# Last expert stage: gate moved ahead of the second product, expert outputs summed in PSUM, tokens in two halves

### Which function is being tuned?

```python
def _L3_ffn_ref(x, Wr, Wg, Wu, Wd, Sg, Su, Sd):
    ...
    shared = jax.nn.silu(xf @ Sg) * (xf @ Su) @ Sd
    probs = jax.nn.softmax(xf @ Wr, axis=-1)
    topk_p, topk_i = jax.lax.top_k(probs, K)
    ...
    cw = jnp.zeros((T, n_exp), x.dtype).at[jnp.arange(T)[:, None], topk_i].add(topk_p)

    def step(acc, ew):
        wg, wu, wd, c = ew
        y = jax.nn.silu(xf @ wg) * (xf @ wu) @ wd
        return (acc + y * c[:, None], None)
    routed, _ = jax.lax.scan(step, jnp.zeros_like(xf), (Wg, Wu, Wd, cw.T))
    return (routed + shared).reshape(b, s, d)
x = x + _L3_ffn_ref(_layernorm(x, axis=-1), ...)
```

### Which lines change?

A new function, `experts_glu`, takes the last stage over from `experts_sum`. VectorE multiplies the gate onto the 128 inner features of a block, before they are split, instead of onto the 256 output features. The second products of all 18 experts are accumulated in the same PSUM banks, and VectorE adds each bank to the residual once, at the end. Four banks hold the outputs of two blocks only, so the tokens go through in two halves of two blocks, every expert is visited twice, and its weights are loaded and split at each visit.

```diff
-def experts_sum(core, kind, x, acc, gate_rows, experts, tiles, w1, w2, b1=None, b2=None, hidden=None, final=None):
+def experts_sum(core, kind, x, acc, gate_rows, experts, tiles, w1, w2, b1=None, b2=None, hidden=None):
...
-            if final is not None:
-                for t in range(NB):
-                    sp.wait_ge(added, START + 4 + ((experts - 1) * NB + t + 1) * KC)
-                    sp.dma_start(chunks(final)[:, :, blk(t)], acc[:, :, blk(t)]).then_inc(stored, 16)
-                sp.wait_ge(stored, START + 16 * NB)
...
+def experts_glu(core, x, acc, gate_rows, experts, tiles, w1, w2, final):
+    nc = core.nc
+    HALF, BLOCKS = 2, NB // 2
+    STEPS = experts * BLOCKS
+    with ExitStack() as mem:
+        def sb(name, shape, dt=F32):
+            return mem.enter_context(nc.sbuf_tensor(f"{name}_{core.turn}", shape, dt))
+        x_high, x_low = x
+        w_in, w_high, w_low = tiles
+        gate = [sb(f"gate_{j}", [P, BLOCKS * BLK]) for j in range(2)]
+        unit, h, act_g = (sb(n, [P, 2, BLK]) for n in ("unit", "h", "act_g"))
+        h_high, h_low = (sb(f"h_{part}", [P, 2, BLK], F32R) for part in ("high", "low"))
...
+        banks = core.banks8
+        VISITS = HALF * experts
+        def visits(eng, step):
+            for half in range(HALF):
+                for e in range(2):
+                    step(half, e, e, e == 0, False)
+                with eng.Fori(1, experts // 2 - 1) as r:
+                    for j in range(2):
+                        step(half, 2 * r + j, j, False, False)
+                for e in range(experts - 2, experts):
+                    step(half, e, e % 2, False, e == experts - 1)
+        def following(half, e, j, t, last):
+            if t + 1 < BLOCKS:
+                return half, e, j, t + 1
+            if last:
+                return (half + 1, 0, 0, 0) if half + 1 < HALF else None
+            return half, e + 1, 1 - j, 0
+        def visit(half, e):
+            return half * experts + e
+        def at_step(half, e, t):
+            return visit(half, e) * BLOCKS + t
+        def x_block(half, t):
+            return blk(half * BLOCKS + t)
+        @block.sync
+        def _(sp):
+            def fetch_weights(e):
+                for tile, d in zip(w_in, (w1, w2)):
+                    sp.dma_start(tile[:, :, :], d[e, :, :].rearrange("(k p) m -> p k m", p=P)).then_inc(w_loaded, 16)
+            def fetch_gate(half, e, j):
+                at = slice(half * BLOCKS * BLK, (half + 1) * BLOCKS * BLK)
+                sp.dma_start(gate[j][:, :], gate_rows[bass.ds(e, 1), at].broadcast_to([P, BLOCKS * BLK]))\
+                  .then_inc(gate_in[j], 16)
+            def ahead(half, e, j):
+                n = visit(half, e)
+                sp.wait_ge(w_lows, START + 2 * (n + 2))
+                sp.sem_inc(passed, 1)
+                fetch_weights_of(half, e, 2)
+                sp.wait_ge(h_ready, START + (n + 1) * BLOCKS)
+                sp.sem_inc(passed, 1)
+                fetch_gate_of(half, e, j, 2)
...
+            def store(half):
+                for t in range(BLOCKS):
+                    sp.wait_ge(added, START + KC * (half * BLOCKS + t + 1))
+                    sp.dma_start(chunks(final)[:, :, x_block(half, t)], acc[:, :, x_block(half, t)]).then_inc(stored, 16)
+            for j in range(2):
+                fetch_gate(0, j, j)
+            fetch_weights(1)
+            for half in range(HALF):
+                for e in range(2):
+                    ahead(half, e, e)
+                    if half and e:
+                        store(half - 1)
+                with sp.Fori(1, experts // 2 - 1) as r:
+                    for j in range(2):
+                        ahead(half, 2 * r + j, j)
+                if half + 1 < HALF:
+                    for e in range(experts - 2, experts):
+                        ahead(half, e, e % 2)
+            store(HALF - 1)
+            sp.wait_ge(stored, START + 16 * NB)
+        @block.tensor
+        def _(pe):
+            def first(half, e, j, t):
+                n = at_step(half, e, t)
+                pe.wait_ge(w_lows, START + 2 * (visit(half, e) + 1))
+                if not isinstance(n, int) or n >= 2:
+                    pe.wait_ge(unit_ready, START + n - 1)
+                xs = [(x_high[:, k, x_block(half, t)], x_low[:, k, x_block(half, t)]) for k in range(KC)]
+                for m in range(2):
+                    cols = slice(m * P, (m + 1) * P)
+                    split_products(pe, banks[:, 2 * t + m, :],
+                                   [(w_high[j][0][:, k, cols], w_low[j][0][:, k, cols]) for k in range(KC)], xs)\
+                        .then_inc(pair_made, 1)
+            def second(half, e, j, t, begin, end):
+                n = at_step(half, e, t)
+                pe.wait_ge(h_lows, START + n + 1)
+                if begin and half:
+                    pe.wait_ge(added, START + KC * ((half - 1) * BLOCKS + t + 1))
+                for m in range(KC):
+                    cols = slice(m * P, (m + 1) * P)
+                    w, low, high_h, low_h = w_high[j][1][:, 0, cols], w_low[j][1][:, 0, cols], h_high[:, t, :], h_low[:, t, :]
+                    to = banks[:, 4 + 2 * t + m, :]
+                    pe.matmul(to, w, high_h, start=begin, stop=False)
+                    pe.matmul(to, w, low_h, start=False, stop=False)
+                    ins = pe.matmul(to, low, high_h, start=False, stop=end)
+                ins.then_inc(y_made, 1)
+            def step(half, e, j, begin, end):
+                for t in range(BLOCKS):
+                    more = following(half, e, j, t, end)
+                    if more:
+                        first(*more)
+                    second(half, e, j, t, begin, end)
+            first(0, 0, 0, 0)
+            visits(pe, step)
+        @block.scalar
+        def _(act):
+            def weights_high(half, e, j):
+                n = visit(half, e)
+                act.wait_ge(w_loaded, START + n * 32)
+                if not isinstance(n, int) or n >= 2:
+                    act.wait_ge(y_made, START + (n - 1) * BLOCKS)
+                for high, whole in zip(w_high[j], w_in):
+                    nc.scalar.copy(high[:, :, :], whole[:, :, :]).then_inc(w_highs, 1)
+            def step(half, e, j, begin, end):
+                for t in range(BLOCKS):
+                    n = at_step(half, e, t)
+                    act.wait_ge(pair_made, START + 2 * n + 1)
+                    if not isinstance(n, int) or n >= 2:
+                        act.wait_ge(unit_ready, START + n - 1)
+                    nc.scalar.activation(act_g[:, t, :], banks[:, 2 * t, :], ACT.Silu).then_inc(silu_ready, 1)
+                    act.wait_ge(h_ready, START + n + 1)
+                    if not isinstance(n, int) or n >= 2:
+                        act.wait_ge(y_made, START + n - 1)
+                    nc.scalar.copy(h_high[:, t, :], h[:, t, :]).then_inc(h_highs, 1)
+                    if t == 0 and not end:
+                        weights_high(half, e + 1, 1 - j)
+                    elif t == 0 and half + 1 < HALF:
+                        weights_high(half + 1, 0, 0)
+            act.sem_inc(w_highs, 2)
+            visits(act, step)
+        @block.vector
+        def _(dve):
+            def weights_low(half, e, j):
+                n = visit(half, e)
+                for i in range(2):
+                    dve.wait_ge(w_highs, START + 2 * n + i + 1)
+                    low_part(nc, w_low[j][i][:, :, :], w_in[i][:, :, :], w_high[j][i][:, :, :]).then_inc(w_lows, 1)
+            def hidden(half, e, j, t):
+                n = at_step(half, e, t)
+                dve.wait_ge(silu_ready, START + n + 1)
+                dve.wait_ge(pair_made, START + 2 * n + 2)
+                nc.vector.tensor_tensor(unit[:, t, :], act_g[:, t, :], banks[:, 2 * t + 1, :], ALU.mult)\
+                  .then_inc(unit_ready, 1)
+                dve.wait_ge(unit_ready, START + n + 1)
+                dve.wait_ge(gate_in[j], gates_of(half, e, j))
+                nc.vector.tensor_tensor(h[:, t, :], unit[:, t, :], gate[j][:, blk(t)], ALU.mult).then_inc(h_ready, 1)
+                dve.wait_ge(h_highs, START + n + 1)
+                if not isinstance(n, int) or n >= 2:
+                    dve.wait_ge(y_made, START + n - 1)
+                low_part(nc, h_low[:, t, :], h[:, t, :], h_high[:, t, :]).then_inc(h_lows, 1)
+            def gates_of(half, e, j):
+                return START + (visit(half, e) - j) * 8 + 16
+            def outputs(half, t):
+                dve.wait_ge(y_made, START + (half + 1) * STEPS - BLOCKS + t + 1)
+                for m in range(KC):
+                    at = acc[:, m, x_block(half, t)]
+                    nc.vector.tensor_tensor(at, banks[:, 4 + 2 * t + m, :], at, ALU.add).then_inc(added, 1)
+            def step(half, e, j, begin, end):
+                for t in range(BLOCKS):
+                    if begin and half:
```

(39 more changed lines are left out.)

### Where does the old version spend its time?

How to read it: one execution, slowest core, us unless ns; L and a number is a source line. 1 busy time by engine, 2 the same in 40 slices (tenths; PEclk the granted TensorE clock), 3 DMA queues, 4 the chain that set the end, 5 groups by cost and what they waited for, 6 DMA issues and landing times. The chain is left out here.

```text
span 3643.8 us, 101641 instructions
## 1 busy us (share of the span) xinstructions
PE 3074.4 (84%) x42002; PEld 2127.7 (58%) x42002; DVE 1978.7 (54%) x3616; ACT 1243.4 (34%) x2356; POOL 470.1 (13%) x737
## 2 busy tenths in 40 slices
PE   6779999885699997898877768859897978877998
PEld 3367774334388875777744445534544557755776
DVE  3556666745455553555536678462303543337998
ACT  2346553120244543445423410320312332222332
POOL 2233430000000002333213310010000000000000
PEclk8889999985799998999998978879998989988999
DMA  2032213201211102111100012410002410002222
GB/s 70 3 74 50 53 39 128 82 16 18 55 39 46 58 12 59 40 40 39 33 8 14 2 63 66 130 57 9 24 0 73 146 54 2 2 2 81 78 77 74
DMA packets 115790, 174.61 MB, mean 48 GB/s; under 512 B 18802, under 2 KB 86962, under 8 KB 109106
## 3 DMA queue, kind: packets, MB, share of 16 engines
q1 hardware_dynamic: 115540, 170.94, 15.5%
HBM read 164.13 MB, written 4.68 MB: 46 GB/s over the span
## 5 line engine op out<-in xcount | busy, mean ns | idle before, releaser
L117 PE MATMUL banks<-x_high,w_high 128*128 128x512 f32 x800 | 318.2, 398 | 31.4 <-DVEq L1995 18.2
L117 PE MATMUL banks<-x_low,w_high 128*128 128x512 f32 x800 | 315.9, 395 | 0.0
L117 PE MATMUL banks<-x_high,w_low 128*128 128x512 f32 x800 | 315.3, 394 | 0.0
L272 POOL TENSOR_TENSOR diag<-sb_ident,rstd 128x512 f32<-128x512 f32 x68 | 70.7, 1039 | 1893.3 <-DVE rstd L309 1893.3
L1293 ACT ACTIVATE p<-banks,neg 128x257 f32<-128x257 f32 x512 | 201.1, 477 | 154.1 <-DVE neg L1344 154.0
L232 ACT ACTIVATE sq<-cen 128x1024 f32<-128x1024 f32 x68 | 71.9, 1057 | 425.6 <-DVE cen L279 425.6
L1338 DVE COPY k_t<-banks 128x514 f32<-128x514 f32 x128 | 88.8, 694 | 200.7 <-PE banks L117 200.7
L108 DVE TENSOR_TENSOR h_low<-h,h_high 128x512 fp32r<-128x512 f32 x200 | 137.1, 689 | 110.2 <-ACT h L1921 109.4
L117 PEld LDWEIGHTS banks<-x_high,w_high 128*128 128x128 f32 x800 | 152.7, 191 | 74.1 <-DVEq L1995 11.9
L1344 DVE TENSOR_REDUCE neg<-banks 128x2 f32<-128x514 f32 x256 | 165.4, 688 | 53.3 <-PE banks L1233 26.7
L117 PE MATMUL banks<-h_high,w_high 128*128 128x512 f32 x400 | 164.8, 412 | 16.3 <-DVE h_low L108 12.1
(11 more groups left out here) (419 smaller groups left out, 6795.7 us busy)
## 6 DMA issues: line engine op xcount, KB each, us to landing
gate<-scratch_gates SPq DMA_DIRECT2D x34, 1024.0 KB, 4.7
ctx<-in_ctx_t SPq DMA_DIRECT2D x128, 257.0 KB, 2.7
rows<-in_ctx SPq DMA_DIRECT2D x32, 1024.0 KB
w<-in_L_ffn_w SPq DMA_DIRECT2D x16, 512.0 KB, 5.3
q<-in_L_ffn_up_weights SPq DMA_DIRECT2D x7, 1024.0 KB, 4.8
q<-in_L_ffn_down_weights SPq DMA_DIRECT2D x7, 1024.0 KB, 4.7
w<-in_L_ffn_Wgu SPq DMA_DIRECT2D x18, 256.0 KB, 2.7
v_tail<-scratch_tails SPq DMA_DIRECT2D x8, 544.0 KB, 9.9
```

The lines of the kernel that those rows point to most:

```text
L117: ins = pe.matmul(to, w, x, start=(n == 0), stop=(n == last))
L272: nc.gpsimd.tensor_tensor(diag[:, t % 2, :, :], bcast(core.ident[:, :], 4), bcast(rstd[:, 4 * t:4 * t + 4], P, 2), ALU.mult).then_inc(diag ...
```

### How fast was the old version?

| | before |
|---|---|
| median of three runs | 3638.97 us |
| the profiled execution's own time | 3645.95 us |
| its span in the profile | 3643.8 us |
| TensorE busy over the span | 3074.4 us (84%) |
| VectorE busy over the span | 1978.7 us (54%) |
| mean granted TensorE clock | 0.910 |
| ScalarE silu (line 1926), mean | 599 ns |
| VectorE silu times up (line 1954), mean | 684 ns |
| ScalarE h_high (line 1930), mean | 621 ns |
| VectorE h_low in this stage (line 108), mean | 684 ns |
| VectorE gate on the output (line 1972), mean | 686 ns |
| VectorE addition to the residual (line 1977), mean | 692 ns |
| VectorE low parts of one expert's weights, two operations | 685 and 418 ns |
| a gate load of 1024 KB, median from issue to landing | 4.7 us |
| a gate-and-up weight load of 256 KB, median from issue to landing | 2.7 us |

### What did the forecast say?

The prediction took the output-to-h_low loop to bound the last stage before, TensorE after: 31 us saved in steps, some 3 us lost to switch and gates, 1.5 returned at the end, about 29 us; predicted 3610 us, range 3599 to 3627.

### Faster or slower?

New time over old: 0.9901, so faster.

| | before | after |
|---|---|---|
| median | 3641.98 us (4 runs) | 3603.62 us (4 runs, 3600.10 to 3611.66) |
| ratio to before, 95% interval | | 0.9901 [0.9883, 0.9919] |
| the profiled execution's own time | 3645.95 us | 3611.66 us |
| its span in the profile | 3643.8 us | 3609.6 us |
| first product of the stage to the end of the span | 339.1 us | 302.8 us |

The kernel is about 36 us faster by the ratio (0.99% of 3642; by its interval 30 to 43 us; the two medians lie 38.4 us apart). In the profile the last stage starts with its first product of x, at 3304.70 before and at 3306.76 after, and ends with the span: it is 36.3 us shorter.

What follows compares the result with a forecast made beforehand.

Steps and rivals of the forecast that it cites:

- the low part: h_low, last stage: loop from output product over four output operations and h_low to next output lasts 4.48 us, holding TensorE.
- 0.43 us as the wait: TensorE's wait in each 4.535 us step of the last stage; its removal saves 71 × 0.43 = 31 us.
- the removal of four output operations: VectorE, each step: cuts the loop; one gate multiplication is added before h_low, and TensorE then sets the pace.
- The second split of the weights: VectorE, last stage: adds about 1.1 us per two steps and fits, at about 7.3 of 8.2 us.
- the switch between the halves: Last stage, between the two token halves: costs some 3 us together with the earlier need of the first gates.
- the earlier need of the first gates: Last stage, gates needed sooner: costs some 3 us together with the switch between the halves.
- The end: End of the last stage: it is shorter and returns 1.5 us.
- The way to the other side: Last stage's loads: at 96 GB/s two steps take 9.56 us, kernel about 3656 us; slower by over 0.5%: chance 0.05.

### Why was the prediction right?

**What held TensorE.** The prediction read from one step that TensorE did not set the pace, although granted its full clock, but waited for the low part, which stood behind four output operations on VectorE, which themselves waited for TensorE's output product. That was right, and it is the main cause of the measured gain: with VectorE's order alone changed, and all six of its operations a step kept, the time from one output product to the next went from 4.565 to 4.109 us on average, where the whole change brought it to 4.083, and the kernel took 3610.6 us (ratio 0.9901 [0.9873, 0.9929], as the change's 0.9901 [0.9883, 0.9919]).

**How far it falls.** The prediction gave TensorE's eighteen products 4.1 us and 0.43 us as the wait, 31 us in 71 steps. The rows below are the output products of the first and the seventy-first step, first before, then after:

```profile
3312.86 0.40 PE L117 MATMUL banks<-h_high,w_high 128*128 128x512 f32 x1
...
3632.40 0.50 PE L117 MATMUL banks<-h_high,w_high 128*128 128x512 f32 x1
```

```profile
3314.46 0.50 PE L2132 MATMUL banks<-h_high,w_high 128*128 128x512 f32 x1 [0.22 <-DVE h_low L108]
...
3600.24 0.39 PE L2132 MATMUL banks<-h_high,w_high 128*128 128x512 f32 x1
```

The 70 steps between them went from 319.5 to 285.8 us, from 4.565 to 4.083 each: 0.48 us a step, 33.8 us in all. The one step that was read, 4.48 us, was among the shorter ones; a step in which VectorE also split weights took up to 4.80 us.

**Which part of the change pays.** The prediction named the removal of four output operations and did not part that from the order in which they stood. The number of operations was not needed: the order alone gives 34.1 of the 36.3 us by which the stage is shorter, and moving the gate alone, with the outputs still added up by VectorE, gives 32.1 us. What is left, 2 to 4 us of one profile each, the times do not resolve: the ratios to the kernel before are 0.9901 for the change, 0.9901 for the order and 0.9898 for the gate (3603.6 us against 3642.0, 3610.6 and 3610.0 against 3640.1). No run shows that summing in PSUM or the halves bring anything more here. The second split of the weights costs nothing either, because each step after the change leaves VectorE idle: busy for 27.02 of 40 us in the same stretch in which it had 35.91.

**Where the sum was off.** The prediction took 3 us off for the switch between the halves and for the earlier need of the first gates, without a row for either. Neither cost shows. At the switch no step takes more than 4.10 us, and no row of the waits names a gate load. The end, from the seventy-first output product on, is 9.36 us instead of 11.40, so 2.0 us where 1.5 had been put. The start, from the first product of x to the first output product, is 7.70 us instead of 8.16. Together 33.8 + 2.0 + 0.5 = 36.3 us, the whole by which the stage is shorter. The predicted 29 us are short by the 3 us that did not come, by 3 us in the steps, and by 1 us at the two ends.

Inside the start, silu's first operation comes 2.97 us after the first product instead of 4.32, because silu's table is now loaded while TensorE works and not after it; both kernels show it, first before, then after:

```profile
3307.72 1.28 ACT L1926 ACT_TABLE_LOAD   x1 [18.60 <-PE banks L117]
...
3309.02 0.60 ACT L1926 ACTIVATE act_g<-banks 128x512 f32<-128x512 f32 x1
```

```profile
3306.73 1.28 ACT L2163 ACT_TABLE_LOAD   x1 [15.44 <-PEq L78]
...
3309.73 0.60 ACT L2163 ACTIVATE act_g<-banks 128x512 f32<-128x512 f32 x1 [1.72 <-PE banks L117]
```

That is not what the start gained: with the order alone changed, silu still comes 4.32 us after the first product, and the first output product comes after 7.31 us, earlier than after the change. What differs as well is how long TensorE runs at a granted clock of 0.50 there: its products lie 0.43 us apart for 4.7 us before, 3.0 us after, and 2.5 us with the order alone changed.

**The way to the other side.** The prediction's strongest way to a slower kernel was that transfers would hold 96 GB/s, with 896 KB to load per two steps. They reached 136 GB/s in a stretch of 40 us, and no engine waited for them. The 96 GB/s had been demand, not a limit.

**Reading the occupancy.** The Trainium skill's page Perfetto Trace Analysis, section Identifying the Most-Contended Engine, says to optimize the engine with the highest occupancy first, with other measures than this for TensorE. In this stage VectorE's occupancy is no guide: with the order alone changed it rose from 35.91 to 39.25 of 40 us, with the same operations a step, and the kernel became 1% faster. The same page's section Optimization Strategy then asks for the gaps on the engine in question, and for the instruction that ends each. Done for TensorE, the trace agrees with that: the gap ahead of the output product, ended by the low part, was nearly the whole gain (33.8 of 36.3 us lie in the steps).

### What carries over to other kernels?

When an engine with in-order work makes two things, one that another engine waits for and one that nobody waits for, read from a single step in which order they stand, and whether the second waits for the first's consumer: then it is a loop, and its length, not the sum of the operations, is the step. Try the order before the larger rewrite: changing the order of a few lines gave 34.1 us of the stage's 36.3. But fill the wait for the partner engine with other work, since the same operation moved ahead of all output operations made the kernel about 28 us slower.

### What did the runs show of the hardware?

With the low part moved ahead of all output operations, TensorE once per expert waits about 2 us for the split weights. Behind 11 of the 16 waits of that length, shortly after the products have started again, its granted clock halves for about 3 us. The timeline shows the products' distance at one of them, and the stretches the clock (ahead of this wait, behind it, and later; the last row stands behind another wait, of 1.94 us, where the clock stayed):

```profile
3442.41 0.50 PE L117 MATMUL banks<-x_high,w_high 128*128 128x512 f32 x1 [1.95 <-DVE w_low L108]
...
3443.74 0.63 PE L117 MATMUL banks<-x_low,w_high 128*128 128x512 f32 x1
...
3444.17 0.63 PE L117 MATMUL banks<-x_high,w_low 128*128 128x512 f32 x1
...
3444.60 0.63 PE L117 MATMUL banks<-x_high,w_high 128*128 128x512 f32 x1
```

```profile
3433.00:3440.40 7.40, 7.18 (x31) 5.36 (x29) 6.25 (x10) 2.55 (x6) 0.00 (x0) 1.00 0.28 113
3443.20:3446.20 3.00, 3.00 (x8) 2.32 (x8) 2.47 (x4) 0.99 (x2) 0.00 (x0) 0.50 0.46 131
3447.00:3456.00 9.00, 9.00 (x42) 7.40 (x41) 7.20 (x12) 3.16 (x6) 0.00 (x0) 1.00 0.33 117
...
3341.50:3344.50 3.00, 3.00 (x15) 2.45 (x14) 2.42 (x4) 2.33 (x3) 0.00 (x0) 1.00 0.38 131
```

The products start 0.43 us apart at a granted clock of 0.50 (the level of 1.2 GHz) instead of 0.226 us at 1.00 (2.4 GHz). Why the clock fell behind some of these waits and not behind others, the runs do not show. It costs this kernel little, because VectorE sets its pace and waits for TensorE only 0.5 us in all. In the kernel before, with a wait of some 0.4 us in each step, the clock stayed at 1.00 in every stretch of 40 us inside the stage.

The kernel before loads silu's table eight times in this stage, 1283 ns each, and the kernel after once. The Trainium skill's page ScalarE activation tables: per-element evaluation and per-set limits, section Table sets in the compiler and the runtime, says that the loads are placed per block; the eight loads, one in each of the loop's eight passes, agree with it, and the loops of the kernel after, which hold no load at all, show that a loop need not have one. In the steps they cost little, but not nothing. With the gate moved alone, which loads the table eight times as well, one load and what follows it look so:

```profile
3338.59 1.28 ACT L1930 ACT_TABLE_LOAD   x1 [0.64 <-PE banks L117]
...
3339.69 0.39 PE L117 MATMUL banks<-h_high,w_high 128*128 128x512 f32 x1
...
3340.61 0.69 DVE L1958 TENSOR_TENSOR unit<-act_g,banks 128x512 f32<-128x512 f32 x1 [1.59 <-ACT act_g L1930]
...
3343.24 0.69 DVE L108 TENSOR_TENSOR h_low<-h,h_high 128x512 fp32r<-128x512 f32 x1
...
3344.06 0.49 PE L117 MATMUL banks<-h_high,w_high 128*128 128x512 f32 x1
```

Silu is late by the load, VectorE waits 1.59 us for it, and the low part ends at 3343.93, too late for TensorE: this step takes 4.37 us and the next about 4.2, where the others take 4.08. That is some 0.4 us behind each of seven loads, 2.9 us in all, the whole distance of that kernel's mean step (4.124 us) from that of the kernel after (4.083).
